# The order of the tensor engine's work inside one attention step of an adaLN transformer block

### What does this kernel compute?

```python
h = _layernorm(x, axis=-1) * (1 + ca) + sa            # x is (4, 1024, 128)
...
B, S, D = x.shape
H = N_HEADS
hd = D // H                                           # 16 heads of 8
q = (x @ Wq.T).reshape(B, S, H, hd)
k = (x @ Wk.T).reshape(B, S, H, hd)
v = (x @ Wv.T).reshape(B, S, H, hd)
...
scores = jnp.einsum('bhqd,bhkd->bhqk', q, k) / math.sqrt(hd)
attn = jax.nn.softmax(scores, axis=-1)
ctx = jnp.einsum('bhqk,bhkd->bhqd', attn, v)
...
return ctx @ Wo.T
```

### Which lines change?

The order of the tensor engine's work in one step changes; the instructions and the order of the slots stay. Before: score blocks 1 and 2 of the next step, context, score block 3 and block 0 of the step after, two maximum units, then the work beside the step. After: one unit, blocks 1 and 2, the other unit, context, blocks 3 and 0, then the work beside the step. Ahead of each pair of blocks a call of `bank_of` waits until the bank of the pair's second block is free too.

```diff
             def step(s):
 
                 first, second = units(s)
+                if first is not None:
+                    max_scores(first)
                 if s + 1 < ALL_STEPS:
+                    bank_of((s + 1, 2))
                     scores(s + 1, 1)
                     scores(s + 1, 2)
+                if second is not None:
+                    max_scores(second)
                 add_ctx(s)
+                if s + 2 < ALL_STEPS:
+                    bank_of((s + 2, 0))
                 if s + 1 < ALL_STEPS:
                     scores(s + 1, 3)
                 if s + 2 < ALL_STEPS:
                     scores(s + 2, 0)
-                if first is not None:
-                    max_scores(first)
-                    max_scores(second)
                 for what, n in beside(s):
```

### What does the profiler show before the change?

One profiled execution on the slowest core, in us unless ns is written; L12 is line 12 of the kernel. 1 busy time (PEld: TensorE's weight loads), 2 busy tenths in 40 slices (PEclk: granted clock), 3 DMA queues, 4 the chain that ended last, 5 costly groups with the idle time before them and its releaser, 6 DMA issues. The chain is left out here.

```text
span 1086.5 us, 18248 instructions
## 1 busy us (share of the span) xinstructions
PE 904.0 (83%) x5950; PEld 361.3 (33%) x5950; DVE 800.1 (74%) x1093; ACT 729.3 (67%) x1596; POOL 375.0 (35%) x726
## 2 busy tenths in 40 slices
PE   2355599999999898979999988999988689678982
PEld 1222012222222122212222221222221188668982
DVE  3887989999998978868898876899892045513376
ACT  0044078888888887858888876888877366436651
POOL 1332200000002450440354053026306247666883
PEclk9667589999999999989999997999997589968996
DMA  4045421331430000440000011000000021212453
GB/s 126 0 189 188 175 101 62 134 135 57 134 132 29 4 31 2 132 113 30 31 2 31 2 48 37 15 31 1 2 1 26 15 59 55 60 59 60 117 144 106
DMA packets 57243, 72.70 MB, mean 67 GB/s; under 512 B 9697, under 2 KB 37857, under 8 KB 57153
## 3 DMA queue, kind: packets, MB, share of 16 engines
q1 hardware_dynamic: 52608, 62.21, 17.7%
q0 software_dynamic: 4544, 9.35, 2.5%
HBM read 30.08 MB, written 41.06 MB: 65 GB/s over the span
## 5 line engine op out<-in xcount | busy, mean ns | idle before, releaser
L885 DVE TENSOR_REDUCE half_max<-ps_max 128x2 f32<-128x1024 f32 x512 | 603.4, 1219 | 90.7 <-PE ps_max L703 75.2
L818 ACT ACTIVATE probs<-ps_scores 128x512 f32<-128x512 f32 x1024 | 541.4, 603 | 115.0 <-PE ps_scores L724 101.6
L724 PE MATMUL ps_scores<-q_set,k_set 51*128 51x512 bf16 x1024 | 268.2, 399 | 23.7 <-ACT probs L818 11.6
L737 PE MATMUL ps_ctx<-probs,v_grp 128*32 128x512 f32 x2048 | 287.1, 634 | 0.7 <-ACT probs L818 0.7
L703 PE MATMUL ps_max<-k_set,q_set 48*128 48x512 bf16 x1024 | 189.5, 400 | 47.5 <-DVE half_max L885 35.4
L724 PEld LDWEIGHTS ps_scores<-q_set,k_set 51*128 51x128 bf16 x1024 | 69.4, 94 | 352.1 <-ACT probs L818 300.7
L1536 ACT ACTIVATE hid<-ps_up,w_tile 128x128 f32<-128x128 f32 x312 | 89.1, 369 | 63.2 <-PE ps_up L1702 48.9
L636 POOL TENSOR_TENSOR ctx<-turned,inv_sum 128x128 f32<-128x128 f32 x32 | 13.0, 405 | 318.4 <-DVE inv_sum L901 318.4
L1501 POOL DMA_INDIRECT y_rows<-y,y_to x78 | 91.5, 1173 | 46.5 <-DVE y L1573 29.7
L1573 DVE TENSOR_TENSOR y<-ps_down,w_tile 128x128 f32<-128x128 f32 x78 | 22.7, 292 | 104.5 <-PE ps_down L1712 66.4
L703 PEld LDWEIGHTS ps_max<-k_set,q_set 48*128 48x128 bf16 x1024 | 50.9, 96 | 144.2 <-DVE half_max L885 124.8
(11 more groups left out here) (197 smaller groups left out, 648.9 us busy)
## 6 DMA issues: line engine op xcount, KB each, us to landing
slots<-zero_rows SPq DMA_DIRECT2D x43, 387.0 KB, 5.2
q_terms<-parts SPq DMA_DIRECT2D x24, 256.0 KB, 2.5
k_terms<-parts SPq DMA_DIRECT2D x24, 256.0 KB, 3.1
q_set<-q_terms SPq DMA_DIRECT2D x32, 192.0 KB
k_set<-k_terms SPq DMA_DIRECT2D x32, 192.0 KB
slots_in<-slots SPq DMA_DIRECT2D x78, 64.5 KB
rows<-y_rows SPq DMA_DIRECT2D x16, 256.0 KB
q_set<-max_rows SPq DMA_DIRECT2D x128, 3.0 KB
```

The costliest lines, as they stand in the source:

```text
L724: pe.matmul(bank[:], k_set[g % SETS][operand, u, tile * P:(tile + 1) * P], q_set[g % SETS][operand, u, c * BANK:(c + 1) * BANK], start=Tru ...
L737: ins = pe.matmul(ps_ctx[32 * head:32 * head + 32, :], v_grp[g % 2][:, tile, head, :], probs[:, s % RING, head, :], start=tile == 0, stop= ...
L818: act.activation(probs[:, s % RING, place, :], ps_scores[n % BANKS_S][:], ACT.Exp, scale=float(HD) ** -0.5).then_inc(slot_taken, 1)
L885: dve.reduce_max(half_max[g % 2][:, c, 2 * u:2 * u + 2, tile], ps_max[n % 2][:].rearrange("p (r n) -> p r n", r=2), axis=AX.X).then_inc(ma ...
```

### What were the times without the change?

| what | before |
|---|---|
| median of three runs | 1090.67 us |
| the profiled execution's own time | 1088.35 us |
| its span in the trace | 1086.5 us |
| PE (TensorE matmul) busy | 904.0 us, 83% |
| DVE (VectorE) busy | 800.1 us, 74% |
| ACT (ScalarE) busy | 729.3 us, 67% |
| POOL (GpSimd) busy | 375.0 us, 35% |
| mean granted TensorE clock | 0.906 |

### Faster or slower?

The kernel now needs 4.1% more time.

The changed kernel takes 1134.67 us (median of 8 runs, 1131.26 to 1140.45) against 1090.68 us before (8 runs, 1087.64 to 1091.70). The ratio is 1.0414, 95% interval [1.0387, 1.0441]: 44.0 us slower.

A forecast was written before the change was run, and what follows sets the result against it. The prediction took a TensorE-ScalarE loop of 2.39 us to bound the plain step. One unit moved into it costs 242 x 0.22 = 53 us at most, less a fifth, about +41 us: 1132 us, range 1106 to 1146 (8 in 10).

The forecast's parts named there:

- a loop of TensorE and ScalarE: Plain step: blocks, exponential, next pair, context and next blocks follow one another, 2.39 us a step; VectorE needs nearly the same, 2.4 us.
- an exponential was given 0.54 us: In the plain step's chain: the first exponential on blocks 3 and 0 takes about 0.54 us, four pipelined 2.06 us.
- The price of a unit: Between pair and context: the moved maximum unit lengthens a step by about 0.22 us, as a same-shaped block pair holds TensorE.
- the 242 steps with units: Steps with maximum units: each pays at most 0.22 us for the moved unit, at most 53 us in all.
- a fifth: Estimated discount for steps bound by TensorE's extra work or VectorE's extra pieces, leaving about +41 us of 53 us.
- The waits for both banks cost nothing: Ahead of each block pair: waiting for both banks costs nothing, since the second block sets the context's start already.
- The way to the other side: VectorE's feed binds; spread units let it run ahead, recovering part of 75.2 us waited: 1065 us; chance of faster 0.08.

### Why the prediction came out right

**What bounds the step.** The prediction said that a plain step is a loop of TensorE and ScalarE: blocks, exponential, the next pair, context, blocks, 2.39 us. Right. With VectorE's reduction cut from 1.22 to 0.69 us (the maximum taken over half of the keys) the plain steps kept their median of 2.39 us in the old order and 2.61 us in the new one. One size in the chain was misread, without weight for the sum: an exponential was given 0.54 us, and it is listed with 0.60 us (the page's mean is 603 ns); the link goes by the 0.65 us from its start to the next weight load.

**The main cause of the 44.0 us.** One of the two maximum units moved from the gap, in which TensorE waits for an exponential and the unit cost nothing, to the place between the pair of score blocks and the context, where TensorE goes through its list in order and the context waits behind it. The distance from pair to context grew from 0.32 to 0.54 us, the plain step from 2.39 to 2.61 us, and the 155 plain steps together by 34.5 us. With that unit alone put back ahead of the pair the kernel took 1098.94 us, 12.2 us over the kernel before in the same comparison; with the other unit put between pair and context as well, 1184.61 us (one run), 97.9 us over it, and 2.83 us a step.

**The price of a unit.** The prediction took 0.22 us from a pair of score blocks of nearly the same shape (51 rows for 48, 512 columns both); measured 0.22 us for the first unit and 0.22 us for the second. The Trainium skill, "TensorE: Matmul & The Clock Gate", section "Step-by-step: what each phase is for", has a matmul take in one column per cycle, 512 columns in 213 ns at 2.4 GHz, with the drain under the next one. The trace agrees: at a granted clock of 1.00 the unit behind a pair starts 0.22 to 0.23 us later, although its two matmuls are listed with 0.38 us. The same section of the Trainium skill says that TensorE pulls only weight loads ahead and keeps the matmuls in order. The trace shows the order kept: TensorE stood idle for 0.47 us ahead of the pair, with the second unit right behind it in its list.

**How many steps pay.** The prediction multiplied by the 242 steps with units (53 us) and took off what it called a fifth, for steps bound by extra work of TensorE or VectorE, to +41 us. A fifth of 53 is 10.6, so its own terms give +42.6 us; it took off 12. The 242 steps grew by 44.3 us, so the discount that held is 9 us: the 155 plain steps paid in full (34.5 us), the other 87, with a transpose or routing work, paid 9.8 us for 19.1 at full price. (The rest of the 45.9 us of all 255 steps is 1.5 us in steps without units.) The size of the fifth was a guess with the right reason: with the reduction halved, 16 steps with some routing work grew by 3.5 us, the full 16 x 0.22, where they had grown by 2.0 us with the full reduction, and the cost over all steps was 52.8 us, one execution of each order.

**The waits for both banks cost nothing.** True in the old order: with them alone the kernel took 1089.95 us, ratio 1.0011 [0.9981, 1.0041]. Not shown in the new order: without both waits it took 1121.34 us, 34.6 us over the kernel before in its comparison; with one of them 1133.64 and 1133.92 us, 43.3 and 43.5 us over; with both 44.0 us over; the plain steps had a median of 2.61 us in all four. This step of the prediction is not borne out in full. The 9 us go with the mean granted clock, 0.917 to 0.923 in every execution without the waits and 0.901 to 0.913 in every one with them; why it was higher is open.

**The way to the other side.** Against its forecast the prediction set that spreading the units lets VectorE run ahead, for 1065 us. VectorE did wait less often to be served (TensorE waited 35.3 us for it ahead of the units' weight loads, 124.8 us before), but it waited longer itself, 115.6 us for 75.2, as the whole loop was slower. A steadier feed of an engine that doesn't bound the plain step gave nothing here.

### What carries over to other kernels?

In a list that an engine works through in order, the place of independent filler work sets its price: a unit was free in the gap and cost 0.22 us a step behind it. So look for the idle time in front of an instruction that waits for another engine, and put the filler there, never between the end of that wait and the next thing that the other engine needs. Follow one step's loop link by link in the timeline; the sum of the links is the step, and a moved instruction shows up in one link with its issue distance (0.22 us here) rather than with its listed duration (0.38 us). An engine's busy share or its wait total doesn't say that it binds: VectorE's two reductions fill 2.36 of the 2.39 us of the plain step before, and halving them didn't move that step. It did shorten others, in which VectorE has more to do: the old order went from 1086.76 to 1060.68 us, 7.3 us of it ahead of the first step. So ask of each kind of step by itself what binds it.

### What did the runs show of the hardware that was not expected?

The same loop at the end of the attention, when no units are left, ran at either level of the clock. The windows of two executions that differ only in the two waits (window, length, busy us and instructions of TensorE's matmuls and weight loads, VectorE, ScalarE and GpSimd, granted clock, DMA share, GB/s), first the kernel before, then the one with the two waits added:

```profile
840.00:850.00 10.00, 9.21 (x34) 1.15 (x33) 0.00 (x0) 6.11 (x12) 6.71 (x7) 0.50 0.16 53
```

```profile
840.00:850.00 10.00, 6.80 (x48) 1.40 (x48) 0.00 (x0) 8.41 (x16) 7.67 (x8) 1.00 0.14 46
```

At 0.50, which is 1.2 GHz, a step takes 3.69 us and 34 matmuls are listed as busy for 9.21 of 10 us; at 1.00, which is 2.4 GHz, the same step takes 2.39 us and 48 are busy for 6.80 us. So the slow level here goes with the larger busy share, as fewer matmuls are each listed longer; the share doesn't tell how the level came about. In the trace of before the clock had been at 0.54 in the ten microseconds ahead, and at 0.83 in the other.
